# Sampling stage: the bank of the transposed coefficients joins the ring of spread coefficients (four PSUM banks)

### Which function is being tuned?

```python
sampled = gather(y0i, x0i, (1-ty)*(1-tx)) + gather(y0i, x0i+1, (1-ty)*tx) \
        + gather(y0i+1, x0i, ty*(1-tx)) + gather(y0i+1, x0i+1, ty*tx)
out = jnp.einsum('nhwgk,nhwgkc->nhwgc', mask, sampled)     # 9 points, 8 groups of 16 channels
out = out.reshape(n, L, c) @ op_w.T
```

### What was edited?

The bank `p_tr` goes, and the ring `p_bc` gets a fourth bank. The 25 spreads and the 3 rounds of transposes of a chunk stand in one list of 28 items, and item i uses bank i mod 4. Before it writes its bank, TensorE waits for whoever reads the item four back: ScalarE's store if that was a round, VectorE's multiply or ScalarE's widening if it was a spread. ScalarE stores the rounds ahead of taps 10, 14 and 18 of its order instead of 13, 16 and 20. In the first chunk the first spread waits for all three stores.

```diff
+    STORES = (10, 14, 18)
-        NB = 3
+        NB = 4
+        ORDER = [x for u in range(WIN5) for x in [("spread", u)] + ([("turn", ROUNDS.index(u))] if u in ROUNDS else [])]
+        bank_of = {x: i % NB for i, x in enumerate(ORDER)}
-        p_tr = ps(nc, st, "s_ptr", (P, 2, CH), BF16)
+        def turns(r):
+            return p_bc[bank_of["turn", r]][:].bitcast(BF16).rearrange("p (q w) -> p q w", q=2)
 # ScalarE
-                        if ahead and t in (13, 16, 20):
-                            store_rows(c + 1, 1 - j, (13, 16, 20).index(t))
+                        if ahead and t in STORES:
+                            store_rows(c + 1, 1 - j, STORES.index(t))
 # TensorE
+                def free(c, place):
+                    at, chunk = place - NB, c
+                    if at < 0:
+                        at, chunk = at + len(ORDER), c - 1
+                        if known(c) and chunk < 0:
+                            return
+                    kind_, b = ORDER[at]
+                    if kind_ == "turn":
+                        if known(c) and chunk + 1 >= NCH:
+                            free(chunk, at)
+                        else:
+                            pe.wait_ge(stored, (chunk + 1) * 3 + b + 1)
+                    elif kind[b] == "c":
+                        pe.wait_ge(widened, chunk * NC + TAPS["c"].index(b) + 1)
+                    else:
+                        pe.wait_ge(mul, chunk * ND + dve_taps.index(b) + 1)
                 def turn(c, r):
-                    if not known(c) or c * 3 + r:
-                        pe.wait_ge(stored, c * 3 + r)
+                    if not known(c) or c:
+                        free(c - 1, ORDER.index(("turn", r)))
                 def spread(c, j, t):
                     if t % 10 == 0:
-                        pe.wait_ge(stored, c * 3 + t // 10 + 1)
-                    b = t - NB if t >= NB else max(u for u in range(WIN5) if u % NB == t)
...
+                        pe.wait_ge(stored, 3 if known(c) and c == 0 else c * 3 + t // 10 + 1)
+                    free(c, ORDER.index(("spread", t)))
-                    pe.matmul(p_bc[t % NB][:], ...)
+                    pe.matmul(p_bc[bank_of["spread", t]][:], sel[:, t % 5, :], AT[j][:, t // 5, :],
                               start=True, stop=True).then_inc(bc, 1)
```

More of the change, by code:

```diff
@@ L480, in store_rows @@
                     q, w = 2 * r, min(2, 5 - 2 * r)
-                    act.activation(AT[j][:, q:q + w], p_tr[0:ROWS, 0:w], ACT.Copy).then_inc(stored, 1)
+                    act.activation(AT[j][:, q:q + w], turns(r)[0:ROWS, 0:w], ACT.Copy).then_inc(stored, 1)
                 def chunk(c, j, n):
@@ L499, in chunk @@
                                 act.wait_ge(mul_c, c * NC + i - 1)
-                            act.activation(wide[(j * NC + i) % 2][:], p_bc[t % NB][:], ACT.Copy)\
+                            act.activation(wide[(j * NC + i) % 2][:], p_bc[bank_of["spread", t]][:], ACT.Copy)\
                                .then_inc(widened, 1)
@@ L579, in multiply @@
                     dve.tensor_tensor(out[:].rearrange("p (a b) -> p a b", a=HALF),
-                                      p_bc[t % NB][:].rearrange("p (a b) -> p a b", a=HALF),
+                                      p_bc[bank_of["spread", t]][:].rearrange("p (a b) -> p a b", a=HALF),
                                       window(n, h, t), ALU.mult).then_inc(mul, 1)
@@ L618, in turn @@
                         pe.wait_ge(low, c + 1)
-                    if not known(c) or c * 3 + r:
-                        pe.wait_ge(stored, c * 3 + r)
+                    if not known(c) or c:
+                        free(c - 1, ORDER.index(("turn", r)))
                     for q in range(2 * r, min(2 * r + 2, 5)):
                         for t in range(TPC):
-                            last = pe.transpose(p_tr[0:ROWS, q % 2, t * P:(t + 1) * P],
+                            last = pe.transpose(turns(r)[0:ROWS, q % 2, t * P:(t + 1) * P],
                                                 parts[:, t, q].rearrange("p a b -> p (a b)"), ident[:])
```

### Where does the old version spend its time?

One profiled execution on the slowest core, in us unless ns is written; L12 is line 12 of the kernel. 1 busy time (PEld: TensorE's weight loads), 2 busy tenths in 40 slices (PEclk: granted clock), 3 DMA queues, 4 the chain that ended last, 5 costly groups with the idle time before them and its releaser, 6 DMA issues. The chain is left out here.

```text
span 1752.9 us, 43125 instructions
## 1 busy us (share of the span) xinstructions
PE 1279.6 (73%) x13859; PEld 840.3 (48%) x13860; DVE 1043.4 (60%) x2372; ACT 756.4 (43%) x2019; POOL 622.6 (36%) x678
## 2 busy tenths in 40 slices
PE   4863877787878975888787887985211369999964
PEld 2541333333333322566565665335211369999962
DVE  5996788878787512676575676465332434444434
ACT  1204333434433251555454555782221147777640
POOL 2001677777777700000000000003656635555540
PEclk9985899999999986899898999895555579999995
DMA  2000000000000000000000000004111112222219
GB/s 105 0 0 10 1 1 1 0 0 0 0 0 0 1 5 24 3 4 4 3 3 4 3 4 3 2 3 173 42 38 46 53 47 67 67 67 67 64 45 288
DMA packets 56950, 54.72 MB, mean 31 GB/s; under 512 B 10335, under 2 KB 48735, under 8 KB 56439
## 3 DMA queue, kind: packets, MB, share of 16 engines
q1 hardware_dynamic: 46071, 31.12, 6.0%
q0 software_dynamic: 8448, 17.58, 3.0%
q10 hardware_dynamic: 2304, 4.20, 0.7%
HBM read 29.93 MB, written 23.00 MB: 30 GB/s over the span
## 5 line engine op out<-in xcount | busy, mean ns | idle before, releaser
L2068 ACT ACTIVATE e_hT<-e_ph,e_b 128x128 f32<-128x128 f32 x544 | 155.1, 370 | 86.6 <-PE e_ph L2025 64.4
L427 POOL TENSOR_TENSOR s_pc<-s_wide,VP 128x512 f32<-128x512 f32 x112 | 152.9, 1366 | 91.8 <-ACT s_wide L500 50.9
L639 PE MATMUL s_pbc<-s_AT,s_sel 120*128 120x512 bf16 x400 | 139.4, 397 | 62.5 <-DVE s_pa L579 30.0
L500 ACT ACTIVATE s_wide<-s_pbc 128x512 f32<-128x512 f32 x112 | 66.7, 596 | 274.0 <-PE s_pbc L639 246.3
L1705 POOL MEMSET m_total<- 128x8 f32 x1 | 0.1, 109 | 497.2 <-POOLq L1470 497.2
L418 POOL TENSOR_TENSOR s_acc<-s_acc,s_pb 128x512 f32<-128x512 f32 x112 | 153.3, 1369 | 55.1 <-DVE s_pb L579 54.8
L1309 ACT ACTIVATE a_E<-a_E,a_nm 128x96 f32<-128x96 f32 x512 | 142.7, 361 | 68.4 <-DVE a_nm L1385 68.2
L2036 PE MATMUL e_py<-e_w,e_hT 128*128 x1088 | 150.8, 282 | 7.2 <-ACT e_hT L2068 7.2
L650 PE MATMUL s_pout<-s_pa,s_opT 128*128 128x512 f32 x288 | 154.1, 617 | 0.0
L2025 PE MATMUL e_ph<-e_xT,e_w1s 128*128 128x128 f32 x1088 | 148.0, 280 | 0.7 <-issue 0.5
L2006 POOL DMA_INDIRECT picks<-e_yw,e_rows x136 | 134.1, 986 | 22.6 <-POOL e_tick L2004 17.8
(11 more groups left out here) (219 smaller groups left out, 2586.4 us busy)
## 6 DMA issues: line engine op xcount, KB each, us to landing
e_rows<-slots SPq DMA_DIRECT2D x136, 66.0 KB
c_y<-picks SPq DMA_DIRECT2D x32, 256.0 KB
X<-in_x SPq DMA_DIRECT2D x8, 512.0 KB, 8.5
e_w<-in_w SPq DMA_DIRECT2D x2, 2048.0 KB, 12.5
out<-c_o ACTq DMA_DIRECT2D x16, 256.0 KB
picks<-e_yw,e_rows POOLq DMA_INDIRECT x136
slots<-m_pay,m_pos POOLq DMA_INDIRECT x128
m_pad<-in_c_pad SPq DMA_DIRECT2D x1, 1056.0 KB, 4.7
```

The costliest lines, as they stand in the source:

```text
L427: nc.gpsimd.tensor_tensor(prod_c[k][:].rearrange("p (a b) -> p a b", a=HALF), wide[k][:].rearrange("p (a b) -> p a b", a=HALF), window(n, ...
L639: pe.matmul(p_bc[t % NB][:], sel[:, t % 5, :], AT[j][:, t // 5, :], start=True, stop=True).then_inc(bc, 1)
L2068: ins = act.activation(hT[j % 2][:, q, :], p_h[j % 2][:, q * P:(q + 1) * P], ACT.Gelu, bias=b1[:, bass.ds(e, 1), q:q + 1].rearrange("p o h ...
```

### What were the times without the change?

| | |
|---|---|
| median of 3 runs | 1752.45 us (1748.06 to 1752.97) |
| profiled execution | 1754.79 us, its span 1752.9 us |
| mean granted TensorE clock | 0.867 of full speed |
| busy over the span: TensorE / VectorE / ScalarE / GpSimd | 1279.6 / 1043.4 / 756.4 / 622.6 us |
| first and last spread matmul start | 159.6 / 607.2 us |

### What happened to the run time?

New time over old: 0.9725, so faster.

The kernel after took 1702.74 us, the median of 8 runs (1698.68 to 1707.24), against 1751.76 us (8 runs) before: a ratio of 0.9725, 95% interval 0.9706 to 0.9743, or 49 us less. The forecast was 1730 us, a gain of 22 us; the direction was right and the forecast gain less than half of what came.

What follows compares the result with a forecast made beforehand. Handing over of banks was taken to bound the sampling stage; 0.7 + 0.8 = 1.5 us a chunk over some 15 chunks made about 22 us, so 1752 - 22 = 1730 us. No range was given, only a slower case of 1775 us.

Steps and rivals of the forecast that it cites:

- handing over banks: Fast sampling stage: no engine fills a chunk of about 28 us; waits for banks set the pace.
- The ceiling set for the gain: The most to be had: VectorE's 16.1 us of waiting in four chunks, 4.0 us a chunk.
- three or four taps of look-ahead: Spreads 20 to 24, 0 to 8, 12 and 16 wait for a tap four or more back instead of three.
- the ring waits: TensorE's waits for a bank of the ring, 4.1 us a chunk, counted at about a fifth: 0.8 us.
- the rounds' waits: TensorE's waits for ScalarE to empty the transposes' one bank, 1.3 us a chunk, counted at half: 0.7 us.
- the rotation of banks: Rounds using banks in rotation, with stores two or three taps earlier, were to end the rounds' waits for stores.
- spread 12, held up by the weight products: Spread 12, delayed by VectorE's weight products of 1.72 us each, was to gain from waiting on a tap further back.
- the first chunk changes nothing on balance: First chunk: its first spread waits for all three stores, but its rounds follow at once; no net change.
- The way to a slower kernel: Spreads wait for 0.88 us stores, delaying GpSimd: 0.5 us at three rounds over 15 chunks, 1775 us; held unlikely.

### Why was the prediction right in direction and wrong in size?

A spread is the matmul that gives a tap's coefficients to its channels, a round one group of transposes for the next chunk, and the seam the step from tap 24 of a chunk to tap 0 of the next. The main cause of the 49 us is two waits that broke the flow once in every chunk, and neither needs the fourth bank to be removed. The first is a store of transposed coefficients that stood one place too late in ScalarE's order: the kernel before with only the three stores moved ahead took 1721.75 us, ratio 0.9836, and with only the first of them moved ahead by one place the ratio was 0.9906. The second is the seam between chunks, where 25 taps over three banks gave taps 24 and 0 the same bank: the kernel before with only tap 24 in another bank gained 19.6 us, ratio 0.9893. Both together, still with three banks and a separate bank of the transposes, gave the ratio 0.9745 (1706.62 us), against 0.9725 (1702.74 us) for the whole change.

**That the pace is set by handing over banks, and not by any engine's work: right.** The busy times of a chunk stayed (VectorE 23.4 and 23.25 us, TensorE 22.28 and 22.01 us at full clock) while the chunk went from 27.9 to 25.4 us. The ceiling set for the gain, VectorE's 4.0 us of waiting for spreads in a chunk, held too: those waits fell to 2.0 us.

**That three or four taps of look-ahead is the difference at the chunk's start and end: wrong, and the step that failed.** The prediction took the look-ahead of the kernel before as three taps everywhere, and so priced the ring waits, 4.1 us a chunk, at about a fifth, 0.8 us. At tap 0 it was one tap: the bank is the tap's number modulo three, so the last user of tap 0's bank is tap 24, the tap just before it. Putting only that wait back into the kernel after lengthened the stretch of spreads by 21.9 us, from 401.9 to 423.8 us. Holding every other look-ahead to three taps, with the seam whole, changed it by 1.0 us (400.9 us). So the gain of the ring sat in one tap out of 25. At full clock that tap is worth 1.1 us a chunk (27.9 to 26.8 us with tap 24 alone in another bank) to 1.2 us (25.4 to 26.6 us with the wait put back). That the 0.8 us came near is luck: the fifth had no row behind it, and the look-ahead that it priced was worth nothing.

**That the rounds' waits are worth half of 1.3 us a chunk: mis-sized.** The stores moved alone gave 1.3 us a chunk at full clock, all of it rather than half, because the wait lies just where VectorE has used up its spreads: after its weight products it finishes three taps in a row and before the change it then idled 0.59 us before tap 13, and 0.20 and 0.56 us before taps 16 and 20 (means, the chunks with a fall of the clock among them). The prediction gave part of the credit to the rotation of banks. The rotation brings nothing beside the early stores: with the rounds in one bank and each waiting for the store before it, the stores early and tap 24 in another bank, the time was that of the change, within 0.2 us a chunk.

**That spread 12, held up by the weight products, gains: true and without effect.** Its spread came 1.7 us earlier (12.41 instead of 14.10 us into the chunk), but the second round, next in TensorE's order, then waited for the same product of tap 9. With spread 12 held back to 14.43 us the chunk was no longer.

**A part not in the sum: TensorE's clock.** Before, in five of the thirteen middle chunks the granted clock averaged 0.94, TensorE falling from its 2.4 to its 1.2 GHz level for a part of them. Four of them took 29.6 or 29.7 us instead of 27.9, 4 x 1.7 = 7 us, and the second chunk 29.0 us, some 1.4 us too many (an estimate: in the kernel after, without a fall there, that chunk is 0.25 us shorter than the later ones). After, there were two such chunks, at 1.3 us each. With the early stores alone there were none in the profile, which accounts for a gain of 28.7 us where 1.3 us a chunk makes about 20. The Trainium skill (TensorE: Matmul & The Clock Gate, section A second HAM failure mode: psum-queue depth-cycling) tells of a kernel that idles briefly between matmul groups as it cycles through PSUM banks, and whose clock swings between its two levels for it. The windows agree that the clock swings in such a stage. They also show that less idle time does not by itself mean fewer falls: in the kernel after TensorE idles 3.3 us of a chunk and fell twice, with the early stores alone it idles 4.4 us and did not fall.

**That the first chunk changes nothing on balance: wrong, and small.** The first spread came 2.0 us earlier (157.6 instead of 159.6 us), though kernels with the same opening differ by as much (158.8 to 160.6 us with the banks of before, 157.6 to 158.6 us with the ring of four). The first chunk took 28.8 instead of 32.6 us, 1.4 us more of a gain than the 2.5 us of a steady chunk; both began it at the lower level of the clock, and in the trace before the clock fell once more within it and in the trace after it did not, so how much of this is the change stays open.

**The way to a slower kernel, a store delaying ScalarE's widenings and so GpSimd: it did not happen.** GpSimd's wait for widened data was 50.9 us before and 47.3 us after over the stage, and ScalarE is busy for 11.5 of 25.3 us.

The sum of the terms as measured, from the starts of spread 0 in the two traces: the 13 middle chunks gave 38.7 us, of which 13 x 2.5 = 32.5 us is the gain at full clock and 4 x 1.7 + 1.4 - 2 x 1.3 = 5.6 us the clock, with 0.6 us left over; the first chunk gave 3.9 us, the fifteenth 3.1 us, the last nothing. Together that is the 45.7 us by which the stretch of spreads became shorter, where the forecast had 15 times 1.5 us, about 22 us: 0.7 and 0.8 us a chunk stood for 1.3 and some 1.2 us, and the clock and the first chunk for nothing. What the medians give beyond that, some 3 us, is within what the start and the stages behind differ by from one kernel's profile to another's.

### What carries over to other kernels?

Where a ring of buffers is used in a loop, work out the distance of reuse for every position, across the end of the body too: when the number of items does not divide by the number of buffers, one position has a much shorter distance, and moving one item to another buffer mends it without a further buffer. In an engine's fixed order, put a short operation that others wait for ahead of one whose own input comes late; a long idle time of that engine just before, ended by another releaser, is the sign of it. And price a wait by where it falls: a wait that strikes when the limiting engine has run out of input is worth all of its length (here 1.3 us of 1.3 us a chunk), and a longer look-ahead elsewhere nothing.

### What did the runs show of the hardware that was not expected?

The falls of TensorE's clock within the stage keep a pattern, and neither the chunk's length nor TensorE's idle time alone sets it. This is read from one profiled execution of each kernel. Every third chunk fell in the kernel before (chunks of 27.9 us) and in the one with tap 24 alone in another bank (26.8 us). Every second one fell, four in all, with the seam's wait put back into the kernel after (26.6 us), and two in the kernel after (25.4 us). None fell with the three stores early (26.6 us), with one store early (27.05 us), with the stores early and tap 24 in another bank (25.5 us), and with no look-ahead over three taps (25.4 us). Each fall cost 1.3 to 1.7 us of a chunk. All fifteen falls in middle chunks began 16.1 to 16.8 us after the spread of tap 0 of their chunk, behind the place where TensorE waits for VectorE's weight products (1.8 us before spread 12 in the kernel before; 1.45 us before spread 10 and 0.7 us before the second round in the kernel after). The kernels without falls have such waits at the same place, so the wait alone does not decide it; what does was not tried.

The same kernel also differed by 0.6% between two chips (1750.41 and 1740.50 us for the kernel before), more than some of the effects here, so times taken on different chips cannot be set side by side without runs of the kernel before on each.
